# Q, K and V projections as three products of scaled fp16 parts, from the third batch on

**Profile.** One profiled execution on the slowest core, in us unless ns is written; L12 is line 12 of the kernel. 1 busy time (PEld: TensorE's weight loads), 2 busy tenths in 40 slices (PEclk: granted clock), 3 DMA queues, 4 the chain that ended last, 5 costly groups with the idle time before them and its releaser, 6 DMA issues.

```text
span 1854.8 us, 45688 instructions
## 1 busy us (share of the span) xinstructions
PE 1768.1 (95%) x18945; PEld 927.0 (50%) x18945; DVE 1406.4 (76%) x4347; ACT 828.9 (45%) x984; POOL 357.4 (19%) x358
## 2 busy tenths in 40 slices
PE   6799999999999999999999999999999999999798
PEld 3344555455554545545445455544555445554454
DVE  6886698857988489875997759986698857988334
ACT  1566223762248422574216742277222762247521
POOL 5213110222112220122202212023120222112100
PEclk8699999999999999999999999999999999999999
DMA  8422540334303533216222164022540334302000
GB/s 236 103 73 49 125 103 13 84 73 116 87 23 80 119 81 81 67 32 159 56 60 78 21 159 98 18 77 54 125 103 13 84 69 117 91 19 62 8 1 23
DMA packets 71662, 140.96 MB, mean 76 GB/s; under 512 B 17376, under 2 KB 36576, under 8 KB 65504
## 3 DMA queue, kind: packets, MB, share of 16 engines
q1 hardware_dynamic: 71456, 138.06, 30.2%
HBM read 73.80 MB, written 57.41 MB: 71 GB/s over the span
## 4 chain that ended last, share of the span: by engine, by line
PE 69%; DVE 12%; ACT 7%; issue 6%; DMA 3%; POOL 2%; SPq 0%; POOLq 0%; DVEq 0%; ACTq 0%
PE psum L596 20%; PE psum L566 19%; PE psum L668 8%; PE psum L555 6%; PE psum L582 6%; ACT region L846 5%; PE psum L520 4%; DVE mx L1162 3%; PE psum L497 3%; DMA k_st<-scratch 2%; PE psum L762 2%; DVE mx L1158 2%; PE psum L486 2%; DVE dump L1166 1%; POOL rstd L943 1%
## 5 line engine op out<-in xcount | busy, mean ns | idle before, releaser
L846 ACT ACTIVATE region<-psum 128x1024 f32<-128x1024 f32 x576 | 555.9, 1027 | 244.3 <-PE psum L596 243.7
L1162 DVE TENSOR_REDUCE mx<-psum 128x1 f32<-128x512 f32 (+2 forms) x1120 | 573.2, 525 | 101.8 <-PE psum L596 93.6
L566 PE MATMUL psum<-region,w 128*128 128x512 f16 x2048 | 519.9, 378 | 0.0
L596 PE MATMUL psum<-k_st,q_st 96*32 96x512 bf16 (+7 forms) x3768 | 457.1, 331 | 28.4 <-DVE mx L1158 7.6
L839 ACT ACTIVATE region<-psum 128x512 f16<-128x512 f32 x256 | 152.8, 597 | 556.8 <-PE psum L566 444.7
L596 PE MATMUL psum<-q_st,k_st 99*32 99x512 bf16 (+4 forms) x5976 | 329.0, 327 | 22.6 <-ACT region L846 12.4
L668 PE MATMUL psum<-region,v_all 128*32 128x256 f32 (+3 forms) x4096 | 321.4, 406 | 5.5 <-issue 3.4
L952 POOL TENSOR_SCALAR_AFFINE_SELECT region<-region 128x512 f32<-128x512 f32 x256 | 169.5, 681 | 717.4 <-ACT region L846 716.6
L566 PEld LDWEIGHTS psum<-region,w 128*128 128x128 f16 x2048 | 195.2, 97 | 213.3
L596 PEld LDWEIGHTS psum<-k_st,q_st 96*32 96x32 bf16 (+1 forms) x3768 | 151.0, 96 | 257.7 <-DVE mx L1166 49.9
L1166 DVE CUSTOM_DVE_ANT_0 dump<-psum,tri_sb 128x128 bf16<-128x128 f32 x896 | 234.8, 280 | 0.0
(11 more groups left out here) (102 smaller groups left out, 1222.0 us busy)
## 6 DMA issues: line engine op xcount, KB each, us to landing
scratch<-parts SPq DMA_DIRECT2D x62, 384.0 KB, 4.4
q_st<-scratch SPq DMA_DIRECT2D x31, 768.0 KB, 7.0
k_st<-scratch SPq DMA_DIRECT2D x31, 768.0 KB, 8.5
scratch<-parts SPq DMA_DIRECT2D x62, 256.0 KB, 4.5
region<-in_xt SPq DMA_DIRECT2D x8, 1024.0 KB, 11.1
x_res<-in_x SPq DMA_DIRECT2D x8, 1024.0 KB, 10.2
out<-y SPq DMA_DIRECT2D x16, 512.0 KB, 3.0
scratch<-parts SPq DMA_DIRECT2D x62, 128.0 KB, 4.3
```

The lines of the kernel that those rows point to most:

```text
L566: mm = pe.matmul(psum[:, q, :], w1[:, c, o * P:(o + 1) * P], a[:, c, :], start=(c == 0 and i == 0), stop=(c == 7 and i == 1), skip_group_c ...
L596: mm = pe.matmul(psum[i:i + columns[0], bank, col:col + n], weights[..., at + i:at + i + columns[0]], moving, start=start, stop=stop, skip ...
L846: act.activation(probs[:, U % RING, 2 * h:2 * h + 2, :], psum[:, 2 * h:2 * h + 2, :], ACT.Exp, scale=SCALE).then_inc(exp_done, 1)
L1162: op = dve.tensor_reduce(mx[:, g % 2, j, t, a // BANK:a // BANK + 1], psum[:, bank, col:col + wide], AX.X, ALU.max)
```

**Timings so far.**

| | before |
|---|---|
| median of 3 runs | 1863.89 us (1863.87 to 1866.49) |
| profiled execution, its own time | 1856.52 us |
| its span | 1854.8 us |
| TensorE busy | 1768.1 us (95%) |
| VectorE busy | 1406.4 us (76%) |
| ScalarE busy | 828.9 us (45%) |
| GpSimd busy | 357.4 us (19%) |
| granted TensorE clock, mean | 0.985 |
| TensorE in the chain that ended last | 69% |
| VectorE, ScalarE in that chain | 12%, 7% |

**Computes.**

```python
q, k, v = x @ wq, x @ wk, x @ wv            # per head: 16 columns
q, k = rope(q), rope(k)
scores = where(causal, q @ k.T / 4, -inf)
x = layernorm(x + (softmax(scores) @ v) @ wo)
h = relu(s0 * concat([x, -x]) @ (k0 ? 1 : -1)) * 2
h = relu(s1 * h @ (k1 ? 1 : -1)) * 2
out = layernorm(x + s2 * h @ (k2 ? 1 : -1))
```

**Patch.** Batches 0 and 1 project in fp32 as before. From batch 2 on, each fp32 product becomes three fp16 products: x and w are scaled by a power of two, rounded to a high part (`x_h`, `w_h`), and the rest goes to a low part (`x_l`, `w_l`); high times high, high times low and low times high are summed in PSUM. The powers come from the largest absolute value of x and of each weight, found over the partitions by one more step (`SCALES`) among the steps of the maxima: diagonal matrices of the partition maxima are multiplied by ones. Batch 1 makes the weights' scales and parts beside those of x. The scales are taken back in V's copy and in the two rope operations. `x_t` is now loaded ahead of the second store of the result and of the fourth stack. The low x part lies over the region of `x_t`, the low weights over `w_qkv`; some buffers share space (`o_second` and `o_scaled` with `x1_lo` and `x1_hi`).

```diff
+SCALES = (G - 1, None, 0)                  # in MX_ORDER behind step n == 12 of the last group
+X_TOP_AT = tuple(SCALES_AT - 8 + 2 * i for i in range(4))
+X_LESS_AT = tuple(SCALES_AT + 10 + 2 * i for i in range(4))
+W_TOP_AT = tuple(SCALES_AT - 36 + 4 * i for i in range(3))
+W_LESS_AT = tuple(SCALES_AT + 11 + 2 * i for i in range(3))
+ROUND_X = (2, 1)
...
                 max_rows(b, 1)
+                if not last:
+                    load_xt(b + 1, f)
                 if f is not None:
                     store_out(f, 1)
                 stack(b, 3)
-                if not last:
-                    load_xt(b + 1, f)
...
+            XW = ((x_h, w_h), (x_h, w_l), (x_l, w_h))
+            WX = ((x_h, w_h), (x_l, w_h), (x_h, w_l))
...
                     for c in range(NC):
-                        mm = pe.matmul(psum[:, t // 2 - (0 if first(b) else 2 * h), (t % 2) * D:(t % 2 + 1) * D],
-                                       x_t[:, c, t * P:(t + 1) * P], w_qkv[:, c, 0, :],
-                                       start=(c == 0), stop=(c == NC - 1), skip_group_check=True)
+                        for i, (xs, ws) in enumerate(((x_t, w_qkv),) if plain(b) else XW):
+                            mm = pe.matmul(psum[:, bank, (t % 2) * D:(t % 2 + 1) * D],
+                                           xs[:, c, t * P:(t + 1) * P], ws[:, c, 0, :],
...
                 for c in range(NC):
+                    for i, (xs, ws) in enumerate(((x_t, w_qkv),) if plain(b) else WX):
+                        mm = pe.matmul(psum[:, bank + h, :],
+                                       ws[:, c, 1 + n % 2, (n // 2) * P:(n // 2 + 1) * P],
+                                       xs[:, c, h * BANK:(h + 1) * BANK],
...
+                        pe.wait_ge(diag_done, b)
+                        n0 = 0 if b == 1 else 3
+                        pe.matmul(psum[:, mx_bank(b, e), n0 * P:4 * P], ones[:, :],
+                                  diags[:, n0:4, :].rearrange("p n d -> p (n d)"),
+                                  start=True, stop=True, skip_group_check=True).then_inc(mx_mm, 1)
...
+            def round_x(b):                                        # ScalarE
+                act.wait_ge(up_done, b - 1)
+                act.wait_ge(qk_mm, b * 4)
+                act.activation(x_h[:, :, :], x_t, ACT.Copy, scale=up[:, 3:4]).then_inc(xh_done, 1)
+                if b == 2:
+                    for n in range(3):
+                        act.activation(w_h[:, :, n, :], w_qkv[:, :, n, :], ACT.Copy, scale=up[:, n:n + 1])\
+                            .then_inc(wh_done, 1)
...
+                        if (g, u) == ROUND_X and 0 < b < B - 1:
+                            round_x(b + 1)
...
-                dve.tensor_tensor(turned, ps, cos_sb[:, :], ALU.mult).then_inc(cos_done, 1)
+                    dve.scalar_tensor_tensor(out=turned, in0=ps, scalar=down[:, 1 + n % 2:2 + n % 2], in1=cos_sb[:, :],
+                                             op0=ALU.mult, op1=ALU.mult).then_inc(cos_done, 1)
...
+            def top_of_w(n):
+                dve.tensor_reduce(tops[:, n:n + 1], w_qkv[:, :, n, :], AX.XY, ALU.max, apply_absolute_value=True)                    .then_inc(w_top_done, 1)
...
+                dve.tensor_reduce(x_tops[:, i:i + 1], quarter(x_t, i), AX.X, ALU.max,
+                                  apply_absolute_value=True).then_inc(x_top_done, 1)
...
+            def find_scales(b, e):
+                dve.tensor_reduce(top_max[:, n0:4], psum[:, mx_bank(b - 1, e), n0 * P:4 * P]
+                                  .rearrange("p (n d) -> p n d", d=P), AX.X, ALU.max).then_inc(mx_read, 1)
...
+                dve.tensor_scalar(bound[:, n0:4], top_max[:, n0:4], 2.0 ** -60, None, ALU.max).then_inc(bound_done, 1)
+                dve.tensor_scalar(power[:, n0:4].bitcast(U32), bound[:, n0:4].bitcast(U32), EXPONENT, None,
+                                  ALU.bitwise_and).then_inc(power_done, 1)
+                dve.tensor_scalar(up[:, n0:4].bitcast(U32), power[:, n0:4].bitcast(U32), -1.0,
+                                  float((TOP + 254) << 23), ALU.mult, ALU.add).then_inc(up_done, 1)
+                dve.tensor_scalar(down[:, :], power[:, 0:3], power[:, 3:4], 2.0 ** (-2 * TOP), ALU.mult, ALU.mult)\
+                    .then_inc(down_done, 1)
...
+            def less_x(b, i):
+                dve.scalar_tensor_tensor(out=quarter(x_l, i), in0=quarter(x_t, i), scalar=up[:, 3:4],
+                                         in1=quarter(x_h, i), op0=ALU.mult, op1=ALU.subtract).then_inc(xl_done, 1)
+            def less_w(n):
+                dve.scalar_tensor_tensor(out=w_l[:, :, n, :], in0=w_qkv[:, :, n, :], scalar=up[:, n:n + 1],
+                                         in1=w_h[:, :, n, :], op0=ALU.mult, op1=ALU.subtract).then_inc(wl_done, 1)
```

More of the change, by code:

```diff
@@ L24 @@
 import numpy as np
-F32, BF16, F16, U8 = mybir.dt.float32, mybir.dt.bfloat16, mybir.dt.float16, mybir.dt.uint8
+F32, BF16, F16, U8, U32 = (mybir.dt.float32, mybir.dt.bfloat16, mybir.dt.float16, mybir.dt.uint8,
+                           mybir.dt.uint32)
 ALU, ACT, AX = mybir.AluOpType, mybir.ActivationFunctionType, mybir.AxisListType
@@ L50 @@
 W1_SCALE = 1.0 / 16
+TOP = 14
+EXPONENT = 0x7f800000
 OUT_FACTOR = 2.0 * 2.0 * 2.0 / W1_SCALE
@@ L96 @@
             MX_ORDER.append((g - 1, None, None))
+        if g == G - 1 and n == 12:
+            MX_ORDER.append(SCALES)
 MX_ORDER.append((G - 1, None, None))
 MXB = len(MX_ORDER)
+SCALES_AT = MX_ORDER.index(SCALES)
+QUARTER = 512
+X_TOP_AT = tuple(SCALES_AT - 8 + 2 * i for i in range(4))
[3 more added lines that the diff above has]
+ROUND_X = (2, 1)
 TURN_AT = [MX_ORDER.index((g, None, None)) for g in range(G)]
@@ L153, in first, with plain @@
     return isinstance(b, int) and b == 0
+def plain(b):
+    return isinstance(b, int) and b < 2
 def build(nc, x, wq, wk, wv, wo, k0, k1, k2, s0, s1, s2, cos, sin, ident, tri, xt, out, scratch, sums_hbm):
@@ L167, in build @@
         w_qkv = sb("w_qkv", [P, NC, 3, D], F32)
+        w_h = sb("w_h", [P, NC, 3, D], F16)
+        w_l = w_qkv[:, :, :, :].bitcast(F16)[:, :, :, 0:D]
         w_o = sb("w_o", [P, NC, D], F32)
@@ L189, in build @@
         x1 = sb("x1", [P, T, D], F32)
+        x_h = sb("x_h", [P, NC, S], F16)
+        ones = sb("ones", [P, P], F32)
+        x_tops = sb("x_tops", [P, 4], F32)
+        tops, top_max, bound, power, up = (sb("tops", [P, 4], F32), sb("top_max", [P, 4], F32),
+                                           sb("bound", [P, 4], F32), sb("power", [P, 4], F32), sb("up", [P, 4], F32))
+        down = sb("down", [P, 3], F32)
         v_all = sb("v_all", [P, T, H * V_ROW + 32 - V_ROW], F32)
@@ L198, in build @@
         swapped, turned, rest = rope_buf[:, 0, :], rope_buf[:, 1, :], rope_buf[:, 2, :]
+        diags = swapped[:, 0:4 * P].rearrange("p (n d) -> p n d", d=P)
         region = sb("region", [P, 8192], F32)
@@ L202, in build @@
         x_t = region[:, 6144:8192].rearrange("p (c n) -> p c n", c=NC)
+        x_l = region[:, 6144:7168].bitcast(F16).rearrange("p (c n) -> p c n", c=NC)
         halves = region[:, :].bitcast(F16).rearrange("p (a f n) -> p a f n", a=4, f=F // P)
@@ L214, in build @@
         attn_t = (attn_t0, attn_t1)
-        o_second = sb("o_second", [P, S], F32)
+        x1_hi = sb("x1_hi", [P, NC, S], F16)
+        x1_lo = sb("x1_lo", [P, NC, S], F16)
+        o_second = x1_lo[:, :, :].rearrange("p c n -> p (c n)").bitcast(F32)
         o_bufs = (o_t, o_second)
-        o_scaled = sb("o_scaled", [P, S], F32)
+        o_scaled = x1_hi[:, :, :].rearrange("p c n -> p (c n)").bitcast(F32)
         recip_rows = turned
@@ L226, in build @@
         turn_bufs = ((swapped, turned, rest), (attn_flat, attn_t0[:, :], o_t[:, :]))
-        x1_hi = sb("x1_hi", [P, NC, S], F16)
-        x1_lo = sb("x1_lo", [P, NC, S], F16)
         y = sb("y", [P, 4, D], F32)
@@ L263, in build @@
         mx_mm, mx_read = sem("mx_mm"), sem("mx_read")
+        w_top_done, top_done, diag_done = sem("w_top_done"), sem("top_done"), sem("diag_done")
+        x_top_done = sem("x_top_done")
+        bound_done, power_done, up_done, down_done = (
+            sem("bound_done"), sem("power_done"), sem("up_done"), sem("down_done"))
+        xh_done, xl_done, wh_done, wl_done = sem("xh_done"), sem("xl_done"), sem("wh_done"), sem("wl_done")
         m_found = sem("m_found")
@@ L495, in project_v @@
                 for t in range(4 * h, 4 * h + 4):
+                    bank = t // 2 - (0 if first(b) else 2 * h)
                     for c in range(NC):
-                        mm = pe.matmul(psum[:, t // 2 - (0 if first(b) else 2 * h), (t % 2) * D:(t % 2 + 1) * D],
-                                       x_t[:, c, t * P:(t + 1) * P], w_qkv[:, c, 0, :],
-                                       start=(c == 0), stop=(c == NC - 1), skip_group_check=True)
+                        for i, (xs, ws) in enumerate(((x_t, w_qkv),) if plain(b) else XW):
```

(126 more changed lines are left out.)

**Predicted.** TensorE's queue was taken to bound the kernel unless another chain ends later, with VectorE nearly as full. 1864 - 28 saved + 24 added + 4 once gave 1864 us, leaned to 1860, 8 in 10 between 1846 and 1874.

**After the run.** Slower: a run takes 0.72% more time than it did.

The changed kernel takes 1874.8 us (median of 6 runs, 1869.34 to 1876.87) against 1863.8 us before (6 runs): 1.0072 times as long, 95% interval 1.0055 to 1.009. It is slower by 0.7%, which is clear of the noise but under 2%, and lies just above the top of the predicted range.

A forecast was written before the change was run, and what follows sets the result against it.

The forecast's parts named there:

- added waits: TensorE waiting for VectorE's added 6 us among the score maxima: 2 to 4.5 us, with the scales product some 4 a batch.
- the scales step: A small product and about ten small VectorE steps per batch, counted within some 4 us a batch of added cost.
- The saving: TensorE's Q/K blocks and V halves: about 1.05 us from each of four, last half 0.5; 4.7 us a batch, 28 in six.
- the third Q/K block and half of the fourth: These run while the norm's chain still ends last, so their cheaper products give nothing.
- ScalarE's rounding: ScalarE rounds 2048 columns of x in one piece, nearly 2 us, ahead of an exponential TensorE waits for; partly hidden.
- the earlier load of x: Loading x earlier takes it away from the stack loads, but TensorE barely idles there: nothing.
- The one-time cost: Making the weight parts, once, in the second batch: 4 to 5 us.
- The lean of 4 us: From the sum of 1864 to 1860 us, because waits may overlap better, stalls giving the other engines slack.
- strongest way to the slow side: VectorE's 6 us and ScalarE's 2 add in full, six batches, 8 against 4.7: about 1875 us; slower had chance 0.30.

The follow-up runs named there:

- the products alone: Changed kernel without maxima over x or weights, scales step or low parts; all three products read high parts rounded once: 1839.49 us, 0.9902 times the kernel before.
- the repeated comparison: The changed kernel itself, nothing altered, run once more on another chip beside the kernel before (1860.12 us): 1874.87 us, ratio 1.0075.

**Why the prediction was wrong.**

The prediction said 1860 us with a range of 1846 to 1874; measured were 1874.8 us. The picture was right in kind: less work for TensorE, more for VectorE in the stretch where both are nearly full, and the two about balancing. Its sum was 28 us saved, 24 us of added waits and 4 us once, with 4 us taken off for overlap; three of these terms were off, all the same way. The step that failed is the added waits: 24 us were forecast, 4 us in each of six batches, and some 33 us came.

**Main cause.** The preparation of the scaled parts costs more in each batch than the products save. The products save 4.0 us a batch; made among the score maxima, the preparation makes TensorE wait and costs 5.2 us (the stretch is 4.3 us longer though it holds 0.9 us less of products; in the third batch TensorE's time outside its busy spans grew from 0.8 to 4.4 us there, nearly all of it waits for VectorE to read scores). With the products alone the kernel took 0.9902 times the time before, with all preparation 1.0072 times: the preparation is worth 1.7%, some 32 us. Leaving out VectorE's four maxima over x and four differences brought 20 us (3.7 us in the stretch of each batch), and leaving out the scales step on top another 15 us, 10 us of them in the stretch where it stands. By the times the two parts add up to more than the whole, since the start of the run differs between executions (see below). The stretches themselves add up: from the second batch to the eighth they are 34.2 us longer together than with the products alone, 22.7 us of it by VectorE's pieces on x, 10.4 us by the scales step and 1.1 us by the work on the weights and the rounding.

**The saving, predicted 4.7 us a batch, 28 us in six; measured 4.0 and 24.** Twelve fp16 products of 512 columns were taken at 0.217 us each, 2.6 us; they took 2.70 us, and V's halves 2.74 and 2.81 us. So each block gave 0.92 to 1.02 us instead of 1.05, the last half block 0.43 us instead of 0.5, and V's two copies on ScalarE, on the chain between them, now take 1.13 us where they took 1.04. That the third Q/K block and half of the fourth save nothing, because the norm's chain ends last there, was borne out. The trace agrees with a note of the Trainium skill, FP8 and Floating Point Precision, section TensorE Precision Notes, that an fp32 product goes through the array four times: four fp32 products of 512 columns took 3.63 us, 0.91 us each, and an fp16 one 0.22 us, so three for one saves a quarter.

**The added waits, predicted about 4 us in each of six batches, measured 5.2, and 1.3 us in the last batch, which was priced at nothing.** This is the step that failed most. VectorE's added work was sized well: 5.8 us in the third batch's stretch, forecast 6. How much of it would be hidden was not. VectorE was idle for 7.1 of the 36.6 us before (29.48 busy), but 4.4 us of that lay behind the last read of scores, where no added piece stands. Of the 2.7 us among the reads only 0.7 us were filled, so the stretch lost nearly as much as was added. The pieces also stand wider apart than the prediction had them (573 to 589 us): the four differences stand at steps that come at 587 to 593 us in the kernel before.

Its parts were also laid out wrongly:

- The scales step was taken as one small product and a few tiny operations inside the same 4 us. It costs 1.5 us a batch, measured between two kernels that both leave VectorE's pieces on x out. Even in the last batch, where no x is prepared and only the product with ones and its read remain, the stretch is 1.2 us longer with it than without (36.7 against 35.4 us). It is one more step in every batch (149 instead of 148) of the two-deep alternation of writes and reads, and TensorE's wait behind it is 1.11 us instead of 0.58; a wait of 0.29 us for an exponential appears too. Both of the longer waits fall on a multiplication of 1024 columns that holds VectorE for 1.22 us in every one of the kernels; that the new step shifts the alternation against it fits, but was not tested by itself.
- ScalarE's rounding was given up to 2 us, partly hidden. It costs nothing: with it left out in five batches, the stretch stayed at 41.1 us and the kernel at 1875.04 us. It falls under a wait that TensorE has for VectorE anyway.

**Nothing from the earlier load of x.** No part of the loss: with the load back in its old place the stretch stayed at 41.1 us and the kernel took 1876.42 us, no less than with the early load.

**The one-time cost, predicted 4 to 5 us.** The second batch's stretch is 44.6 us where later ones are 41.1, 3.5 us more (4.4 us more when the kernel ran again), of which the kernel with the products alone shows 2.2 us (38.1 against 35.9), where ScalarE rounds the weights and x once. About right.

**The lean of 4 us.** The bare sum was 1864 us; 4 us were then taken off because "stalls give the other engines slack". No trace shows that: the third to seventh batches all pay about the same stretch, 40.8 to 41.8 us. Without the lean, and with the three terms as measured, the account is: +4.3 us in the stretch and -3.1 us behind it, so 1.2 us in each of five batches; in the second batch +8.0 and -3.1; in the eighth +1.3. That is 12 us, where the medians show 11 us and, in the repeated comparison, 14.8 us. The two traces differ by 17.1 us: these 12 us, 6.5 us in the first batch, and about 1.5 us less in other places.

**Luck.** The prediction's strongest way to the slow side ended at about 1875 us, which is the time measured, but it got there by adding VectorE's 6 us and ScalarE's 2 us in full, less what idle time absorbs. ScalarE's 2 us cost nothing, and the scales step, of which that way counted only VectorE's tiny operations, costs 1.5 us: the number met the time, its parts did not.

**What stays open.** In the profiled executions the first batch ends 6.5 us later than before (7.8 us when the changed kernel ran again), though none of the new products runs in it. The granted clock shows it: after falling to the lower level (0.5, 1.2 GHz) near 34.5 us, it is back at the higher one by 76 us in the kernel before, and not before 85 us in the changed one. The windows, before and then after:

```profile
36.00:76.00 40.00, 28.85 (x142) 10.74 (x144) 33.94 (x71) 17.16 (x9) 11.12 (x6) 0.51 0.72 176
76.00:86.00 10.00, 9.16 (x224) 4.54 (x224) 9.06 (x18) 5.82 (x6) 2.29 (x5) 1.00 0.01 3
```

```profile
36.00:76.00 40.00, 28.88 (x138) 10.72 (x136) 33.62 (x69) 17.16 (x9) 10.83 (x5) 0.50 0.72 177
76.00:86.00 10.00, 9.21 (x132) 4.30 (x136) 6.43 (x14) 4.09 (x4) 1.20 (x2) 0.51 0.01 2
```

TensorE was busy for the same 28.9 us of the 40 in both, so its busy time does not tell the two apart. Executions of the kernel before on the chips of the experiments had mean clocks of 0.982 to 0.985, those of the changed kernel 0.979 to 0.983, so part of the difference seems to be regular. From the end of the first batch on, the changed kernel's trace is 10.6 us longer than that of before, and the repeated one 12.3 us; the medians of the repeated comparison differ by 14.8 us, so some 2 to 4 us may belong to the start. Of the change, only the filling of `ones`, one scales step and the place of the next load of x act in the first batch. None of them alone is the reason: the kernel with the products alone has neither of the first two, and its first batch ended 10.6 us later than before; with the load in its old place it still ended 3.7 us later. What moves the start stays open. It also limits what the times can tell: four executions of the kernel with the products alone took from 1834.6 us at a mean clock of 0.984 to 1844.5 us at 0.978. Whether the pieces would cost less at steps where VectorE has slack, or on another engine, was not tried.

**What to carry to other kernels.**

Where one engine feeds another through two buffers, added work costs what does not fit in the idle time at that very place, not in the idle time of the whole stretch: here 5.8 us more of VectorE cost 5.2 us, though it had 7.1 us idle in the stretch, of which only 2.7 us lay among the steps where the work was added. Price each place where work is added by the gaps in that engine's timeline there, and count a new turn of the buffers as a cost of its own, even if its work is tiny. Work on an engine that waits in any case (ScalarE's 2 us here) can be free; a preparation done for the whole batch is best judged by a run that has the benefit alone, since that gives the most it may cost (19 us here by the times, 22.7 us by the traces from the end of the first batch on).

**What was not expected of the hardware.**

- A chain of operations on one column, each reading the one before, starts one every 0.19 us on VectorE (594.17, 594.36, 594.55 us), though each handles 1 element per partition; the listed duration is 0.15 us. The one behind them, which does not read its direct forerunner's output, starts 0.08 us after it (594.63 us). The Trainium skill, VectorE: DVE Perf Modes, section on the TRN2 errata, states a fixed extra latency per instruction with an operand in SBUF. The trace shows a fixed part for each instruction, but not that SBUF is its reason: a maximum over 512 columns is listed with 0.66 us from SBUF and 0.67 us from PSUM.
- A maximum over 512 fp32 columns of x in SBUF holds VectorE for 0.59 us (585.52 to 586.11 us), one over 512 columns of PSUM for 0.61 us (584.91 to 585.52 us): hardly less.
- The 1 MB load of x landed in 5.1 us when it was alone in its queue, and in 11.1 us right behind a stack load of 768 KB; nothing waited for it in either place.
